# Graph attention over sorted edges: window bases of the two streams clamped apart, stores ordered per stream, loads issued ahead of stores

**Profiler page.** The page is one execution under the profiler, slowest core; times in us unless marked ns, Lnnn a source line. Parts: engine busy times, 40 slices in busy tenths (PEclk is TensorE's granted clock), DMA queues, the critical chain, the costliest instruction groups (busy, mean ns, idle before and its releaser), DMA issues.

```text
span 601.0 us, 12926 instructions
## 1 busy us (share of the span) xinstructions
PE 469.4 (78%) x3356; PEld 436.8 (73%) x3356; DVE 505.0 (84%) x2303; ACT 314.6 (52%) x981; POOL 383.1 (64%) x403
## 2 busy tenths in 40 slices
PE   1399888888888986987977878869879887788750
PEld 1398878777777876976877868758868776787750
DVE  7379999999999997997896978979969878799730
ACT  0566656666665665564654655646636545555200
POOL 5777777777777777777777777777777776000000
PEclk9959999999999899898997997988979889979965
DMA  4515645656556556565565565465645555433322
GB/s 116 154 40 155 168 140 146 173 149 170 157 151 178 157 149 172 150 166 154 149 173 147 154 170 150 139 174 153 184 141 156 158 146 138 138 119 119 117 92 88
DMA packets 95435, 87.89 MB, mean 146 GB/s; under 512 B 38524, under 2 KB 89090, under 8 KB 95362
## 3 DMA queue, kind: packets, MB, share of 16 engines
q1 hardware_dynamic: 82818, 67.78, 37.6%
q0 software_dynamic: 12544, 19.29, 13.5%
HBM read 58.12 MB, written 28.90 MB: 145 GB/s over the span
## 4 chain that ended last, share of the span: by engine, by line
DMA 31%; SPq 20%; DVE 18%; POOL 13%; issue 13%; ACT 2%; PE 1%; DVEq 0%
DMA out_dram<-xw 21%; DMA xw<-in_x_dram 9%; SPq L223 8%; SPq L225 7%; POOL xs L279 7%; POOL xd L279 6%; DVE xw L530 5%; SPq L234 3%; DVE hot L509 2%; SPq L214 2%; DVE mv L449 1%; DVE zinv L519 1%; DVE stats L440 1%; DVE hout L523 1%; DVE stats L441 1%
## 5 line engine op out<-in xcount | busy, mean ns | idle before, releaser
L358 PE MATMUL ps<-w_all,tT 97*128 97x96 f32 (+1 forms) x1176 | 186.9, 313 | 71.0 <-DVE msgs L500 66.8
L358 PEld LDWEIGHTS ps<-w_all,tT 97*128 97x128 f32 x1176 | 174.3, 206 | 90.1 <-issue 90.0
L279 POOL DMA_INDIRECT xs<-in_x_dram,idx x196 | 191.5, 977 | 64.0 <-issue 59.4
L279 POOL DMA_INDIRECT xd<-in_x_dram,idx x196 | 189.9, 969 | 59.8 <-issue 59.8
L376 PE MATMUL ps<-msgs,hot 128*128 128x104 f32 x1164 | 194.5, 293 | 17.5 <-DVE hout L523 17.4
L376 PEld LDWEIGHTS ps<-msgs,hot 128*128 128x128 f32 x1164 | 165.7, 206 | 27.8 <-issue 27.8
L530 DVE TENSOR_TENSOR xw<-hout,xw 128x576 f32<-128x576 f32 x98 | 73.8, 753 | 40.9 <-DMA xw<-in_x_dram 40.6
L289 ACT ACTIVATE lnv<-mv,eps 128x4 f32<-128x4 f32 x98 | 29.1, 297 | 115.4 <-DVE mv L449 115.3
L309 ACT ACTIVATE tT<-ps 96x768 f32<-96x768 f32 x98 | 78.0, 796 | 6.9 <-PE ps L349 6.6
L349 PE MATMUL ps<-ident,hb 128*96 128x128 f32 x392 | 73.9, 284 | 9.7 <-ACT hb L299 9.7
L320 ACT ACTIVATE msgs<-clip 128x16 f32<-128x16 f32 x98 | 21.1, 215 | 114.2 <-DVE clip L496 114.2
(11 more groups left out here) (79 smaller groups left out, 435.0 us busy)
## 6 DMA issues: line engine op xcount, KB each, us to landing
xw<-in_x_dram SPq DMA_DIRECT2D x196, 144.0 KB, 2.2
out_dram<-xw SPq DMA_DIRECT2D x196, 144.0 KB
ea<-in_edge_attr_dram SPq DMA_DIRECT2D x27, 336.0 KB
xs<-in_x_dram,idx POOLq DMA_INDIRECT x196
xd<-in_x_dram,idx POOLq DMA_INDIRECT x196
ea<-in_edge_attr_dram SPq DMA_DIRECT2D x1, 288.0 KB
erow<-in_src_dram SPq DMA_DIRECT2D x1, 49.0 KB
erow<-in_dst_dram SPq DMA_DIRECT2D x1, 49.0 KB
```

Of the source, the lines that this page charges most:

```text
L279: nc.gpsimd.indirect_dma_start(into[:, j % RING, k, :], None, x[:, :], bass.IndirectOffsetOnAxis(ap=idx[:, side, 2 * j + k:2 * j + k + 1], ...
L358: last = nc.tensor.matmul(ps[:, 2 + 2 * b + k, lo:hi], tT[:, b, k, part * P:(part + 1) * P], w_all[:, lo:hi], start=True, stop=True)
```

**Starting point.**

- time, median of 3 runs: 604.18 us (602.72 to 604.29)
- profiled execution, its own time: 602.78 us
- its span: 601.0 us
- TensorE matmul busy: 469.4 us (78%)
- VectorE busy: 505.0 us (84%)
- ScalarE busy: 314.6 us (52%)
- GpSimd busy: 383.1 us (64%)
- granted TensorE clock, mean: 0.917
- bytes moved: 87.89 MB, 146 GB/s
- store and load of a window: 144 KB each, 196 of each

**Reference program.**

```python
# x 50000x96; src, dst 25000 edges sorted by dst; edge_attr 25000x96; 8 heads of 12
h = relu(layernorm(x))
Q, K, V = h @ Wq + bq, h @ Wk + bk, h @ Wv + bv      # split into heads
E = edge_attr @ We + be
score = exp(clip((K[src] * Q[dst] / sqrt(12) * E).sum(-1), -5, 5))
wV = segment_sum(V[src] * score, dst, 50000)
Z  = segment_sum(score, dst, 50000)
out = x + wV / (Z + 1e-6)
```

**Modification.** The bases are clamped with one more row number, the head of stream 1's first tile, limited to 384 at least and LASTB - 1 at most ("part" 0). Bases of stream 0 are at most that less 384, bases of stream 1 after its first at least that plus 1, and the closing window of stream 0 begins at that less 383. So windows of the two streams overlap only between the closing window of stream 0 and the first one of stream 1. A store now waits for the store before it of its own stream, and the closing store of stream 0 for the first store of stream 1 too. The loads of step j + 5, and the loads of edge attributes, are issued ahead of both stores of step j; before, they stood between the two.

```diff
+        part = sb("part", [P, 3])
...
             def store(j, k):
 
+
                 if k == 0:
                     sp.wait_ge(rows_ok, j + 1)
-                    need(sp, stored[1], 16 * j)
-                else:
-                    need(sp, stored[0], 16 * (j + 1 if j < PR - 1 else j))
+                need(sp, stored[k], 16 * j)
+                if k == 0 and j == PR - 1:
+                    sp.wait_ge(stored[1], 16)
                 sp.dma_start(window(out, starts.pop((j, k))), xw[:, j % XW, k, :]).then_inc(stored[k], 16)
...
             for j in range(PR):
-                store(j, 0)
                 at(fetch, j + AHEAD)
                 if j % EL == EL - 4 and (j + 11) // EL < LAPS:
                     edges((j + 11) // EL)
+                store(j, 0)
                 store(j, 1)
...
             V.tensor_copy(left[:, :], dcol[:, :])
-            V.tensor_scalar(base[:, 1:A], heads[:, 1:A], float(LASTB), None, ALU.min)
-            step(V.tensor_scalar(base[:, A:B], heads[:, 1:2], 1.0 - W, 0.0, ALU.add, ALU.max))
-            step(V.tensor_scalar(base[:, A:B], base[:, A:B], float(LASTB - W), None, ALU.min))
+
+            step(V.tensor_scalar(part[:, 0:1], heads[:, 1:2], float(W), float(LASTB - 1), ALU.max, ALU.min))
+            V.tensor_scalar(part[:, 1:2], part[:, 0:1], -float(W), None, ALU.add)
+            V.tensor_scalar(base[:, A:B], part[:, 0:1], 1.0 - W, None, ALU.add)
+            V.tensor_copy(base[:, 1:2], part[:, 0:1])
+            step(V.tensor_scalar(part[:, 2:3], part[:, 0:1], 1.0, None, ALU.add))
+            V.tensor_scalar(base[:, 2:A:2], heads[:, 2:A:2], part[:, 1:2], None, ALU.min)
+            step(V.tensor_scalar(base[:, 3:B:2], heads[:, 3:B:2], part[:, 2:3], None, ALU.max))
+            V.tensor_scalar(base[:, 3:B:2], base[:, 3:B:2], float(LASTB), None, ALU.min)
             V.memset(base[:, B:TILES], float(LASTB))
```

**Effect.** Faster: a run takes 9.9% less time than it did.

The changed kernel took 543.5 us (median of 4 runs, 540.56 to 546.14), the kernel before 603.45 us (4 runs, 600.58 to 604.29): a ratio of 0.901, 95% interval 0.895 to 0.908, so 60 us less. The profiled execution took 545.67 us, its span was 543.9 us.

What follows compares the result with a forecast made beforehand. SyncE's chain of store landings was taken as the bound: 583.6 less 40.6 gives 543 us, about 3 for the last stores makes 546, plus 1 to 2 for VectorE and GpSimd's closeness and about 3 to measured time: 550 us, range 543 to 563.

Steps and rivals of the forecast that it cites:

- SyncE's chain of dependent stores: On SyncE, stores of both streams wait for each other's landings and bound the kernel before: 215.5 us in 96 waits.
- The two terms of the sum: VectorE's 40.6 us of waits for x rows in the last add vanish; stores after it shrink to about 3 us.
- The round of SyncE: On SyncE: stream 0 store, landing, stream 1 store, landing, then the next pair's loads and stores; 5 to 6.7 us.
- GpSimd as the next bound: GpSimd's gathers, ending near 510 us, bound the changed kernel nearly as tightly: last add at 541 to 544 us.
- The feared collision: Paired stores collide with each other and the gathers, each gather slows by a fifth: about 620 us; any slowdown given 0.02.
- The clock: TensorE's granted clock, 0.89 from 360 to 420 us, should rise if the waits are what lowers it.

**Why the prediction was right, and which of its readings were off.**

**The cause.** The main cause of the 60 us is that a store no longer waits for the landing of the other stream's store. With only the old waits put back into the changed kernel it took 606.3 us beside 610.7 us for the kernel before; with only the old place of the loads put back it took 544.8 us on the same chip. The waits are the gain; the order of issue and the clamped bases are worth under 1% with the old waits, and the order nothing that can be seen with the new ones.

**SyncE's chain of dependent stores bounds the kernel before, as forecast: right.** In the kernel before SyncE waited 215.5 us for stores to land, in the changed one 12.1 us. One window buffer and one step of lead more in the kernel before left its time alone (ratio 0.998, 0.995 to 1.002): the x rows came late because SyncE was late, not because they were asked for too late. The Trainium skill, page "DMA: Bandwidth & Descriptors", section on the anatomy of one DMA, puts about 2.0 us of fixed cost on a transfer (its figure is for GpSimd's path), most of it the wait until the write is confirmed. The trace is of that order and somewhat below it: at the end of the kernel before, 11 stores of 144 KB, each waiting for the one before it, took 17.74 us, about 1.7 us apart with the data's own time in it. The chain paid for a landing at each of these stores; the changed kernel issues the two stores of a step within 0.8 us and then waits for the next add, 157.6 us in all.

**The two terms of the sum: right.** VectorE's waits for x rows in the last add, 40.6 us, were forecast to vanish, and did; the last add ended at 540.8 us where 543 was forecast, 42.8 us earlier than before. The stores behind it were forecast to shrink from 17.4 us to about 3; they took 3.1. The forecast of the span, 546 us, stands against 543.9 us. To it the prediction added 1 to 2 us for VectorE and GpSimd being close, which wasn't needed, and 3 us from span to time, where the profiled run shows 1.8; that gave 550 us against 543.5 us measured. The median lies only 0.5 us inside the lower end of the stated range, 543 to 563 us, and two of the four runs (540.56 and 541.33 us) lie below it, so that the range held its median owes something to luck. The prediction's 17.7 us is the length of the row of stores at the end, which begins 2.6 us before the last add ends; its sum doesn't use it.

**The round of SyncE: its order and its size were misread.** The prediction had a round as two stores with a landing behind each, then the loads, in 5 to 6.7 us. In the kernel before the loads stand between the two stores and cover the first landing: from 40 to 578 us SyncE waited 206.2 us at stream 0 stores, for the stream 1 store before, and 3.5 us at stream 1 stores. In the trace 80 rounds average 5.4 us (up to 7.3), but the 12 that carry loads of edge attributes 8.3 us, up to 8.7. There the second store was issued about 1.1 us later and took some 2 us longer to land (4.5 us for 2.4 in two rounds compared, 4.4 for 2.6 on average). The place of the loads isn't the reason: with the old waits and the loads ahead of both stores such rounds took 8.7 us. With most of the edge loads left out the kernel before took 572.3 us instead of 608.3, and the changed kernel 542.5, no different that can be seen from with them. So 12 times 2.9 us, or 35 us, over half of the gain, came from a handful of rounds that the prediction didn't name. The sum came out right all the same, since it was taken from VectorE's waits and from the end of the timeline, which hold this cost whatever causes it.

**GpSimd as the next bound, nearly as tight as VectorE: right.** With VectorE's means and last add cut to half, its busy time fell by 51 us and the time only to 538.4 us, 6.3 us less than the changed kernel with the loads in their old place; VectorE then waited 53.4 us for gathers. GpSimd issues a gather every 1.27 us and is through with them at 507 to 508 us in this kernel, the changed one and the one before (510 forecast). In the changed kernel itself VectorE is the slower one by a little: from 120 to 400 us it waits for anything for 0.3 us in all.

**The feared collision didn't come.** Stores that go out in pairs and slow the gathers were the prediction's strongest way to a slower kernel. In the changed kernel 48 gathers were issued between 360 and 420 us, 47 before, and VectorE's waits for gathers are 11.8 us against 10.9.

**The clock: right in direction.** The granted clock, as a mean from 360 to 420 us, rose from 0.89 to 1.00; TensorE's waits for VectorE's messages in this stretch fell from 11.4 us, the longest 4.4 us, to 5.5 us, the longest 0.5 us. The Trainium skill, page "TensorE: Matmul & The Clock Gate", Part 1, says that idleness lowers the clock to 1.2 GHz and activity gives 2.4 GHz back; these rows agree. By this sum the rise saved little: the end of the last add moved by 42.8 us, of which 40.6 are the vanished waits for x rows, and TensorE holds 1% of the span in the chain of work that set the end of the kernel before. No run changed the clock alone.

**What to carry to other kernels.**

Where one queue issues stores that wait for each other, time a whole round from the issue rows and compare it with the busiest engine's step; look for rounds that carry something extra, since a large load issued ahead of a store makes its landing late and a chain passes all of that on. Count in also the stores that stand in line behind the last computation. If data of two streams can be proved disjoint (here by clamping their bases), separate their waits rather than adding buffers: here one buffer and one step of lead more left the time as it was (ratio 0.998).

**What the runs showed of the hardware that was not expected.**

The store issued right behind two 336 KB loads on the same queue took 4.33 us to land in the kernel before, against 2.25 us for the same store of an ordinary round:

```profile
333.04 2.25 DMA out_dram<-xw
...
350.49 4.33 DMA out_dram<-xw
```

The rows are of the chain of waits of the kernel before. Whether queueing behind the loads or sharing the engines' bandwidth with them makes it late wasn't separated.

TensorE's clock can differ at the very end from one kernel to another with the same work there. The last 36 matmuls took 7.24 us in the profiled run of the changed kernel, and 4.24 us in that of the changed kernel with the loads in the old place:

```profile
531.23 7.24 PE L374 MATMUL ps<-msgs,hotf 128*128 128x104 f32 x36 [1.67 <-DVE hout L525]
...
530.00:535.00 5.00, 3.77 (x18) 3.80 (x19) 1.81 (x3) 0.00 (x0) 0.00 (x0) 0.50 0.17 59
```

```profile
529.07 4.24 PE L374 MATMUL ps<-msgs,hotf 128*128 128x104 f32 x36 [1.67 <-DVE hout L525]
...
530.00:535.00 5.00, 3.30 (x30) 3.13 (x29) 1.35 (x3) 0.21 (x1) 0.00 (x0) 1.00 0.17 59
```

The second row of each is the stretch from 530 to 535 us: the clock was at 0.50 (1.2 GHz) in the first and at 1.00 (2.4 GHz) in the second. The idle time of 1.67 us ahead of these matmuls isn't what lowered it: it had fallen one step earlier, among matmuls that came after 1.75 us of idle time in both runs. The same six took 1.24 us in the first and 0.83 us in the second:

```profile
527.04 1.24 PE L378 MATMUL ps<-msgs,hot 128*128 128x104 f32 x6
```

```profile
525.89 0.83 PE L378 MATMUL ps<-msgs,hot 128*128 128x104 f32 x6
```

What made it fall in one run and not in the other isn't shown. These sums stand on the way to the last add, so the last 36 matmuls alone are 3 us of the difference between the two profiled runs (545.67 and 540.61 us). It may explain why the changed kernel's runs fall into two groups, near 541 and near 546 us; that wasn't tested.
